# A cross-attention and FP4 feed-forward layer on one core: q from pairs of fp16 halves, x added to the output projection on TensorE, its sum copied by ScalarE

### What is the reference?

```python
# x (4, 2048, 512) fp32, ctx (4, 77, 512), mask (1, 1, 2048, 77), 16 heads of 32
x = x + attention(_layernorm(x), ctx, ctx, mask)    # q = ln(x) Wq^T + bq; k, v from ctx; softmax; o Wo^T + bo
x = x + ffn(_layernorm(x))
# fp4_linear(x, w) = fp4_quant_dequant(x) @ fp4_quant_dequant(w).T, blocks of 16 along the last dimension
# ffn(x) = fp4_linear(silu(fp4_linear(x, w_gate)) * fp4_linear(x, w_up), w_down), 512 -> 1408 -> 512
```

### Which lines change?

q's weights and the normed x are written as pairs of scaled fp16 halves, so each of the four contraction blocks takes two products instead of three; the scale of Wq comes from its norm in the set-up stage and is taken out of k. TensorE starts the projection's bank with a product of an identity and xb in fp32, VectorE's addition goes, and ScalarE copies the bank to x1 after the first eight exponentials. In the loop, the split of o into halves stands behind that of xq and the third gate chunk, on ScalarE and VectorE.

```diff
 # set-up, in short: two Square scans of Wq, Wq times its scale (ScalarE), k_room times the inverse (VectorE)
-        wqT = sb("wqT", [P, 2, KC, D], BF16)
+        wqT = sb("wqT", [P, 2, KC, D], F16)
...
+                        act.activation(attn_raw[2], attn_raw[2], ACT.Identity,
+                                       scale=w_full[:, QUERY:QUERY + 1]).then_inc(wq_scaled, 1)
...
+                    own.did(dve.tensor_scalar(k_room, k_room, w_back[:, QUERY:QUERY + 1], None, ALU.mult), k_scaled, 1)
 # TensorE
             def queries(n, groups):
...
                         ins = split_product(q_bank[:, g * P:(g + 1) * P], lambda s: wqT[:, s, kc, g * P:(g + 1) * P],
-                                            lambda s: xnT[:, s, kc, :], False, kc == KC - 1)
+                                            lambda s: xnT[:, s, kc, :], False, kc == KC - 1, PAIRS)
...
             def projection(a):
+                pe.wait_ge(xb_ready, a + 1)
+                pe.matmul(o_bank, ident[:], xb, start=True, stop=False)
                 pe.wait_ge(oT_loaded, 16 * a + 16)
                 for kc in range(KC):
                     ins = split_product(o_bank, lambda s: oT[:, s, kc, :], lambda s: woT[:, s, kc, :],
-                                        kc == 0, kc == KC - 1)
+                                        False, kc == KC - 1)
                 ins.then_inc(o_ps, 1)
 # ScalarE
+            def residual(a):
+                act.wait_ge(o_ps, a + 1)
+                at_least(act, x1_stored, 16 * a)
+                act.copy(x1_new[:], o_bank).then_inc(x1_done, 1)
...
             def step(e, d, f, a, b, n, m):
...
                 if n is not None:
                     exponentials_first(n)
+                if a is not None:
+                    residual(a)
+                if n is not None:
                     exponentials_second(n, range(2))
...
                 if n is not None:
                     probabilities_high(n, 1)
+                if a is not None:
+                    xq_high(a)
+                if f is not None:
+                    silu_chunk(f, 2)
                 if b is not None:
                     o_high(b)
-                if f is not None:
-                    silu_chunk(f, 2)
-                if a is not None:
-                    xq_high(a)
                 if n is not None:
                     probabilities_again(n, 1)
 # VectorE
+            def xn_rest(m):
+                dve.wait_ge(xn_hi, m + 1)
+                own.did(dve.scalar_tensor_tensor(xn_h[:, LO], xn, Q_GAIN * SPLIT, xn_h[:, HI], ALU.mult, ALU.subtract),
+                        xn_lo, m + 1)
...
-            def residual(a):
-                dve.wait_ge(o_ps, a + 1)
-                at_least(dve, x1_stored, 16 * a)
-                dve.wait_ge(xb_ready, a + 1)
-                own.did(dve.tensor_tensor(x1_new[:], o_bank, xb, ALU.add), x1_done, a + 1)
...
             def step(e, d, f, a, b, n, m):
...
                 if m is not None:
-                    half_low(xn_h, xn, xn_hi, xn_lo, m)
+                    xn_rest(m)
                 if n is not None:
                     maximum(n, 0)
                     maximum(n, 1)
                 if a is not None:
-                    residual(a)
                     second_norm(a)
                     second_norm_end(a)
                 if f is not None:
                     h_chunk(f, 0)
...
                 if n is not None:
                     probabilities_low(n, 1)
+                if a is not None:
+                    half_rest(xq_h, xq, xq_hi, xq_lo, a)
+                if f is not None:
+                    h_chunk(f, 2)
                 if b is not None:
                     half_low(o_h, o_sb, o_hi, o_lo, b)
-                if f is not None:
-                    h_chunk(f, 2)
-                if a is not None:
-                    half_rest(xq_h, xq, xq_hi, xq_lo, a)
                 if d is not None:
                     half_rest(h_h, hq, h_hi, h_lo, d)
```

More of the change, by code:

```diff
@@ L28 @@
 X_GAIN = 256.0
+Q_GAIN = 32.0
 H_GAIN = 2048.0
@@ L101, in xattn_fp4_ffn_kernel @@
     PAIRS = [(HI, HI), (LO, LO)]
-    DOWN, GATE_UP = 0, 1
+    DOWN, QUERY, GATE_UP = 0, 1, 2
+    EARLY, LATE = slice(DOWN, QUERY + 1), slice(GATE_UP, GATE_UP + 1)
     SCANS = [(DOWN, n) for n in range(KC)] + [(GATE_UP, n) for n in range(2 * KC)]
@@ L145, in xattn_fp4_ffn_kernel @@
         ident_b = sb("ident_b", [P, P], BF16)
+        minus_ident = sb("minus_ident", [P, P], BF16)
         ones_b = sb("ones_b", [3 * QUAD, P], BF16)
@@ L157, in xattn_fp4_ffn_kernel @@
         t_room = sb("t_room", [P, 4, 2, KC, P], BF16)
-        xnT, qT, oT = (t_room[:, n] for n in range(3))
+        xnT = t_room[:, 0].bitcast(F16)
+        qT, oT = (t_room[:, n] for n in range(1, 3))
         xqT = t_room[:, 3].bitcast(F16)
-        xqT_last = xnT.bitcast(F16)
+        xqT_last = xnT
         halves = sb("halves", [P, 3, 2, D], BF16)
-        xn_h, o_h = (halves[:, n] for n in range(2))
+        xn_h = halves[:, 0].bitcast(F16)
+        o_h = halves[:, 1]
         xq_h = halves[:, 2].bitcast(F16)
@@ L199, in xattn_fp4_ffn_kernel @@
         scan_out = silu_g[:].rearrange("p a w -> p (a w)").bitcast(BF16)
-        squares = sb("squares", [P, len(SCANS)])
-        norm_one = sb("norm_one", [P, 2])
-        norm_all = sb("norm_all", [P, 2])
+        squares = sb("squares", [P, len(SCANS) + 2])
+        norm_one = sb("norm_one", [P, 3])
+        norm_all = sb("norm_all", [P, 3])
         ones_f = sb("ones_f", [P, P])
-        half_exp = sb("half_exp", [P, 2])
-        w_unit = sb("w_unit", [P, 2])
-        w_high, w_full, w_back = (sb(f"w_{n}", [P, 2]) for n in ("high", "full", "back"))
+        half_exp = sb("half_exp", [P, 3])
+        w_unit = sb("w_unit", [P, 3])
+        w_high, w_full, w_back = (sb(f"w_{n}", [P, 3]) for n in ("high", "full", "back"))
         h_floor = sb("h_floor", [P, 1])
         out_back = sb("out_back", [P, 1])
-        norm_ps = q_bank[:, 0:2]
+        q_gain = sb("q_gain", [P, 1])
+        norm_ps = q_bank[:, 0:3]
         w_sc = sb("w_sc", [P, 2, 4, HALF // FP4_BLOCK])
@@ L237, in xattn_fp4_ffn_kernel @@
                  "xnT_loaded oT_loaded xqT_loaded pT0_loaded pT1_loaded hT_loaded hT_late_loaded waits_passed").split())
-        (consts_done, biases_done, bq_ready, prep_ps, prep_hi, prep_lo,
+        (consts_done, biases_done, bq_ready, q_scanned, wq_scaled, ones_ready, k_scaled, prep_ps, prep_hi, prep_lo,
          bk_ready, w_val, w_code, w_snap, w_quant, w_ps, w_hi, w_lo) = (sem(n) for n in (
-             "consts_done biases_done bq_ready prep_ps prep_hi prep_lo "
+             "consts_done biases_done bq_ready q_scanned wq_scaled ones_ready k_scaled prep_ps prep_hi prep_lo "
              "bk_ready w_val w_code w_snap w_quant w_ps w_hi w_lo").split())
@@ L283, in xattn_fp4_ffn_kernel @@
         WK, CTX, WV, KEYS_DONE, WQ, VALUES_DONE, WO = (filled(g) for g in range(7))
-        fill_scale = [SM_SCALE, 1.0, 1.0, 1.0]
-        raw_sems = [wk_loaded, wv_loaded, wq_loaded, wo_loaded]
+        fill_scale = [SM_SCALE, 1.0, 1.0 / SPLIT, 1.0]
+        raw_sems = [(wk_loaded, 16), (wv_loaded, 16), (wq_scaled, 1), (wo_loaded, 16)]
         LEAD = 4
@@ L366, in _ @@
             scan_rows(7)
-            sp.wait_ge(prep_lo, KEYS_DONE)
+            sp.wait_ge(k_scaled, 1)
             sp.dma_start(k_scratch.rearrange("b p w -> p b w"), k_all.rearrange("p b s g k -> p b (s g k)")).then_inc(kv_stored, 16)
@@ L616, in _ @@
             own.after()
-            own.did(pool.tensor_copy(ident_b[:], ident[:]), consts_done, 1)
+            own.did(pool.tensor_copy(ident_b[:], ident[:]))
+            own.did(pool.tensor_tensor(minus_ident[:], zeros_b[:], ident[:], ALU.subtract), consts_done, 1)
             own.restart()
@@ L647, in weight_end, with norm_inverse @@
                                            spread(w_sc[:, half], 3, width // FP4_BLOCK), ALU.mult), w_quant, at)
[L649 to L652, removed]
+            def norm_inverse(kinds):
+                which = 1 if kinds == EARLY else 2
+                pool.wait_ge(norm_ready, which)
+                own.did(pool.tensor_tensor(norm_all[:, kinds], norm_all[:, kinds], half_exp[:, kinds], ALU.pow),
+                        norm_root, which)
             for i in range(KC):
@@ L663, in _ @@
                     split_bq()
-                    norm_inverse(DOWN)
-            norm_inverse(GATE_UP)
+                    norm_inverse(EARLY)
+            norm_inverse(LATE)
             own.restart()
@@ L779, in split_product, with norm_sum @@
                 return ins
[L781 to L784, removed]
+            def norm_sum(kinds):
+                pe.wait_ge(norm_summed, 1 if kinds == EARLY else 2)
+                pe.matmul(norm_ps[:, kinds], ones_f[:], norm_one[:, kinds], start=True, stop=True).then_inc(norm_ps_done, 1)
             for n, (kind, what) in enumerate(fills):
@@ L792, in _ @@
                         waited.add(which)
```

(99 more changed lines are left out.)

### What does the profiler show before the change?

How to read it: one execution, slowest core, us unless ns; L and a number is a source line. 1 busy time by engine, 2 the same in 40 slices (tenths; PEclk the granted TensorE clock), 3 DMA queues, 4 the chain that set the end, 5 groups by cost and what they waited for, 6 DMA issues and landing times.

```text
span 1686.1 us, 43867 instructions
## 1 busy us (share of the span) xinstructions
PE 1458.9 (87%) x15235; PEld 936.0 (56%) x15300; DVE 1488.0 (88%) x2436; ACT 1263.8 (75%) x2415; POOL 393.8 (23%) x635
## 2 busy tenths in 40 slices
PE   3655799999999999999999999999999999999686
PEld 3343455665556555566555666556665566655443
DVE  5799699999999999999999999999999999999775
ACT  4666677788777887778877788777787777887531
POOL 5232222222222222222222122221212212122120
PEclk7876899999999999999999999999999999999999
DMA  7545687777786777777777767787777777677624
GB/s 250 198 127 121 120 167 167 160 162 176 165 179 160 162 173 172 168 158 160 174 178 172 157 160 167 173 173 156 166 169 177 173 159 161 161 178 163 141 74 95
DMA packets 718018, 272.71 MB, mean 162 GB/s; under 512 B 667578, under 2 KB 669526, under 8 KB 717982
## 3 DMA queue, kind: packets, MB, share of 16 engines
q1 hardware_dynamic: 716814, 272.06, 70.3%
q10 hardware_dynamic: 1168, 0.20, 0.1%
HBM read 73.75 MB, written 34.86 MB: 64 GB/s over the span
## 4 chain that ended last, share of the span: by engine, by line
DVE 37%; ACT 33%; issue 18%; DMA 4%; PE 3%; another core or an unknown queue 1%; DVEq 1%; ACTq 1%; SPq 1%; POOL 0%; POOLq 0%
ACT probs L1147 12%; DVE h_room L1495 7%; DVE h_sc L1459 6%; ACT h_room L1213 5%; ACT p_h L1170 5%; ACT L1147 5%; DVE h_room L1648 4%; ACT silu_g L1141 3%; DVE h_sc L1491 3%; ACT q_room L1205 3%; DVE x_sc L1459 3%; DVE q_room L1628 3%; DVE ln_stats L1612 2%; PE psum L777 2%
## 5 line engine op out<-in xcount | busy, mean ns | idle before, releaser
L851 PE MATMUL psum<-wguT,t_room 128*128 128x352 f16 x4096 | 647.5, 314 | 94.5 <-DMA t_room<-halves 78.5
L851 PEld LDWEIGHTS psum<-wguT,t_room 128*128 128x128 f16 x4096 | 392.5, 98 | 318.5 <-issue 86.7
L777 PE MATMUL psum<-wdT,ph_room 128*128 128x512 f16 x1408 | 317.6, 382 | 8.5 <-DMA ph_room<-h_room 4.3
L1147 ACT ACTIVATE probs<-psum,neg_max 128x77 f32<-128x77 f32 x1024 | 234.8, 350 | 4.9 <-DVE neg_max L1654 4.2
L777 PEld LDWEIGHTS psum<-wdT,ph_room 128*128 128x128 f16 x1408 | 138.3, 98 | 177.4 <-issue 9.4
L686 POOL TENSOR_TENSOR io_room<-io_room,bo_all 128x512 f32<-128x512 f32 x64 | 82.6, 1290 | 595.9 <-DVE h_room L1648 568.7
L777 PE MATMUL psum<-t_room,wqT 128*128 128x128 bf16 x3072 | 198.4, 221 | 0.0
L777 PEld LDWEIGHTS psum<-t_room,wqT 128*128 128x128 bf16 x3072 | 187.8, 99 | 3.0
L777 PE MATMUL psum<-woT,t_room 128*128 128x512 bf16 x704 | 166.5, 386 | 12.2 <-issue 10.1
L1141 ACT ACTIVATE silu_g<-psum,w_back 128x352 f32<-128x352 f32 x256 | 139.7, 546 | 21.6 <-PE psum L851 20.7
L1065 ACT ACTIVATE h_code<-h_room 128x1408 f16<-128x1408 bf16 (+2 forms) x94 | 107.6, 1151 | 62.1 <-DVE h_room L1495 62.1
(11 more groups left out here) (135 smaller groups left out, 2295.8 us busy)
## 6 DMA issues: line engine op xcount, KB each, us to landing
io_room<-in_x_dram SPq DMA_DIRECT2D x128, 256.0 KB, 2.9
x_scratch<-x_new SPq DMA_DIRECT2D x64, 256.0 KB, 2.1
x_cur<-x_scratch SPq DMA_DIRECT2D x64, 256.0 KB, 2.7
out_dram<-io_room SPq DMA_DIRECT2D x64, 256.0 KB, 2.0
t_room<-halves SPq DMA_TRANSPOSE x192, 3.4
raw<-in_L_ffn_w_down_dram SPq DMA_DIRECT2D x4, 704.0 KB, 6.8
raw<-in_L_ffn_w_gate_dram SPq DMA_DIRECT2D x11, 256.0 KB, 2.6
raw<-in_L_ffn_w_up_dram SPq DMA_DIRECT2D x11, 256.0 KB, 2.9
```

What stands on the lines that cost most here:

```text
L777: ins = pe.matmul(dst, left(i), right(j), start=first and n == 0, stop=last and n == len(terms) - 1)
L851: ins = pe.matmul(ps[:, 0:CW], left[:, i, kc, :], wguT[:, which, j, kc, cols], start=(kc == 0 and i == HI), stop=(kc == KC - 1 and i == LO))
L1147: ins = act.activation(probs[:, h, 0:KEYS], score_ps[:, r, g, :], ACT.Exp, bias=neg_max[:, h:h + 1])
```

### How long did it take before?

| what | value |
|---|---|
| time, median of 3 runs | 1689.78 us (1688.87 to 1690.37) |
| profiled execution, its own time | 1687.9 us |
| its span in the trace | 1686.1 us |
| busy: TensorE, VectorE, ScalarE, GpSimd | 1458.9, 1488.0, 1263.8, 393.8 us |
| busy from 240 to 1000 us: TensorE, VectorE, ScalarE | 703.23, 701.54, 611.43 of 760 us |
| one step of the loop, from the h_chunk product at 1001.74 us to the next step's at 1025.09 us | 23.35 us |
| chain that ended last, by engine | VectorE 37%, ScalarE 33%, issue 18%, DMA 4%, TensorE 3% |
| x1 on VectorE (L1670), 128x512 fp32 from PSUM and SBUF, mean | 692 ns |
| ScalarE cast of a PSUM bank of 128x512 fp32 (L1176), mean | 586 ns |
| TensorE's waits: gate product on the transposing DMA of xq, 300 to 1500 us | 67.0 us in 51 steps |

### What was predicted before the run?

The prediction took a ring of VectorE and ScalarE, 23.35 us a step, as the bound. Adding 2.5 us a step over 59 steps (148 us) and a few us of set-up, it forecast 1840 us, range 1790 to 1865 us.

### Faster or slower?

The edit cost 10.5% of the run time.

The kernel after takes 1867.49 us (median of 4 runs, 1865.24 to 1869.14), before 1689.74 us: a ratio of 1.1051, 95% interval 1.1032 to 1.1071. It is 178 us slower; the forecast was 1840 us with a range to 1865 us.

The account below looks back on a forecast made before the run.

Parts of the forecast that it names:

- x1 becoming ready late: VectorE's statistics of x1 wait for ScalarE's copy after eight exponentials, 2.7 us later; waits behind absorb part: +1.8 us a step.
- The removed addition gives nothing: VectorE's dropped addition (0.69 us) lay in the same gap where VectorE now waits for x1, so it saves no time.
- The second cost: With xq split before o, ScalarE's run of four operations and the split of h come about 0.9 us later a step.
- some of the two overlaps, so I take 2.5 us a step: In the loop, the +1.8 us and about 0.9 us were taken to overlap partly: 2.5 us, over 59 steps 148 us.
- a few us: Outside the loop's steps, the scans and scalings in the set-up were forecast to add only a few us.
- TensorE off the ring: TensorE idles in each step, so q's dropped third product and the added identity product were both claimed not to matter.
- the ring of VectorE and ScalarE: In the steady loop, the two engines' mutual waits were said to set the step, 23.35 us, with VectorE busy 92%.
- The chain that ended last: In the kernel before, this chain was claimed to be nearly all VectorE's and ScalarE's, supporting their ring as the bound.
- The other side, near 1680 us: Faster outcome if the projection's sum is copied before VectorE needs it, saving 0.69 us; faster by over 0.2% had chance 0.03.

### Why was the prediction right in its mechanism and missed its range?

The prediction said slower, 1840 us with 1790 to 1865 us as the range; the kernel takes 1867.49 us against 1689.74 us. Its sum was 1690 us, 59 steps of the loop at 2.5 us more each (148 us), and 2 to 3 us for the set-up. The steps are counted here by VectorE's block maxima of xn2, the first operation behind the second layer norm, once a tile.

**The main cause, x1 becoming ready late, was read right.** It said that the copy of x1, put on ScalarE behind eight exponentials, comes at a time when VectorE has long been waiting for x1, and that the fixed order of both engines turns this into idle time. In the kernel after, VectorE stands idle for 3.50 us a step in front of the statistics of x1. With the copy put back on VectorE alone the kernel took 1766.9 us, 101 us less. With VectorE's order changed alone, so that it works on h in this time, it took 1783.8 us, 84 us less, though ScalarE's program was the same; that order also took GpSimd's shift for the second layer norm (`ln_shift`) out from beside VectorE's rescaling of h (0.64 instead of 2.36 us), and the run does not tell the two gains apart. The prediction had the statistics 2.7 us later, with 0.9 us taken up by waits behind them: +1.8 us a step. Counted from VectorE's scaling of h, they start 7.12 us after it instead of 4.47, which is 2.65 us later; from them to the block maxima of xn2 it is 5.22 us instead of 5.95, so 0.73 us is taken up. The stretch grew from 10.42 to 12.34 us, by 1.92 us.

**The removed addition gives nothing: right.** VectorE's busy time fell from 1488.0 to 1444.5 us, and the kernel became slower. The Trainium skill, "Perfetto Trace Analysis", Optimization Strategy, has the reader look for the gaps on the most-contended engine and for what blocks it there. The traces agree: VectorE is the busiest engine of the kernel before in the whole span (88%), and what decided was the new gap of 3.50 us, not its work.

**The second cost, the order of the splits, was read right.** xq cannot be split before VectorE has rescaled it, and o's split, which could fill that time, now stands behind it. The forecast was 0.9 us a step. The stretch from the block maxima of xn2 to the split of h grew by 0.83 us; with the old order alone the kernel took 1818.2 us, 49 us less, and the step 25.24 instead of 26.10 us.

**The step that failed: "some of the two overlaps, so I take 2.5 us a step".** The prediction's own two costs, 1.8 and 0.9 us, add to 2.7 us, and it took 0.2 us off without a row that shows an overlap. The two lie one behind the other on the same ring, and nothing overlaps: 1.92 + 0.83 = 2.75 us, which is 26.10 - 23.35. Over 59 steps 162.5 us were measured, not the 148 us of the forecast.

**A second term was mis-sized: "a few us" in the set-up for all that lies outside the 59 steps, and nothing for the drain.** It is 14.9 us. The start adds 6.7 us; q's set-up and pairs alone added 3.0 of them, and the rest is there in every kernel that keeps TensorE's wait for xb (third tile at 212.7 to 214.0 us, against 206.3 before). No run has that wait alone, so the cause of this rest stays open. The drain adds 8.2 us. The chain of the kernel after that ended last shows why the drain is longer (start, us, what; L694 is GpSimd's addition of the bias, L906 the identity product, L785 the projection, L858 the gate chunk):

```profile
1772.27 2.65 POOL io_room L694
1775.06 2.05 PE psum L906 x2
1777.11 3.21 PE psum L785 x12
1780.32 2.40 PE psum L858 x16
...
1786.04 2.95 DMA io_room<-in_x_dram
1789.06 1.27 POOL io_room L694
1790.47 1.10 PE psum L906 x2
1791.57 2.59 PE psum L785 x12
1794.16 2.40 PE psum L858 x16
```

TensorE now needs x, loaded and with the bias added by GpSimd, before it starts the projection, and the gate chunk that stands behind it in TensorE's order waits too. Before, only VectorE's addition needed it. With the product left out but this wait kept, the drain was still 111.8 us, and it was 111.3 to 114.2 us in every kernel with the wait, whichever engine copied x1; with q by pairs alone, without product or wait, 102.2 us (103.1 us before). Both terms were needed for the miss: with the loop as measured the sum is 1855 us, with only the outside as measured 1852 us, and either is inside the range.

**TensorE off the ring: right for the kernel as it is, wrong as a general statement.** Leaving the identity product out of the kernel after changed the 59 steps by 0.01 us. But with the copy on VectorE and the old order of the splits, the ring of VectorE and ScalarE is shorter than TensorE's, and the step was 23.80 us, the kernel 1733.2 us. Taking the product out of that kernel, with its wait for x, gave 1709.3 us; half of this gain was in the drain (12.0 us), 9.4 us in the 59 steps. Even q by pairs alone, which in the loop takes work from TensorE, left the kernel 20 us slower than before, 18.1 us of it in the 59 steps: in many of them a chunk of TensorE's took up to 4.24 instead of 2.56 us at a lower granted clock (0.97 against 1.00), and VectorE's addition waited up to 1.3 us for the projection behind it. No run holds the clock fixed, so this last cause is read from the timeline alone. The parts do not add up to the whole either: the old order of the splits alone gives 49 us and the copy on VectorE alone 101 us, but both together 134 us, because TensorE's own ring then sets the step.

**The chain that ended last was less theirs than was said.** The prediction called the chain that ended last in the kernel before "nearly all" VectorE's and ScalarE's; its rows give them 70%, with 18% of issue. No term of the sum rested on it.

**The other side, near 1680 us, did not come.** It needed x1 to be copied before VectorE needs it; in the step of the kernel after that was read, x1 was ready at 1016.65 us and VectorE free at 1013.19 us.

### What carries over to other kernels?

When work moves from the busiest engine to another, ask first when the other engine will get to it, counted from the last operation on which both depend, and what stands behind it in the first engine's fixed order; the duration moved is second to that. The two costs here lay one behind the other on one ring and added in full; an overlap is to be claimed only with a row that shows it. A TensorE that is off the ring can become part of it when the ring shrinks, when its granted clock falls behind a longer wait, or in a drain where an input is newly needed one operation earlier. The start and the drain are terms of their own.

### What did the runs show of the hardware?

- GpSimd's product of 128x1 elements (`ln_shift`) took 0.27 us where VectorE's reciprocal ran beside it, 1.73 us in the kernel before beside VectorE's rescaling of h, and 2.36 us in the kernel after, where it started at 1018.65 beside VectorE's rescaling of h (from 1018.62) and ended at 1021.01, just after VectorE's split of the probabilities (1020.16, 0.80 us). ScalarE's second norm waited 1.31 us for it, but VectorE then only 0.27 us for the norm. The Trainium skill, "SBUF — State Buffer", SBUF: two separate sides, says that VectorE, in an operation with two SBUF inputs against one of GpSimd that reads SBUF, and GpSimd hold a shared port pair exclusively, for a whole instruction; by that rule GpSimd waits for the end of both of VectorE's operations, and the trace agrees.
- An fp32 product of 128x512 took 1.12 us on TensorE in two records; twelve bf16 products of the same shape took 2.75 us, 0.23 us each.
- TensorE's granted clock was lower with less work: 0.97 with q by pairs alone, 1.00 with the identity product besides (both 240 to 1000 us). In these two kernels TensorE waited 1.3 to 2.5 us and 1.3 to 1.9 us ahead of the chunk behind q's products. The wait does not settle it alone: in the kernel after it was 2.5 to 2.6 us in every step, and the same 16 products took from 2.56 to 4.24 us.
- ScalarE's copy of x1 between exponentials needed no table load: the exponentials went on at 1016.48, 0.47 us after the copy began.
